# A first slice in quarters on two queues, and a hold ahead of the second halves

**Profile.** The page is one execution under the profiler, slowest core; times in us unless marked ns, Lnnn a source line. Parts: engine busy times, 40 slices in busy tenths (PEclk is TensorE's granted clock), DMA queues, the critical chain, the costliest instruction groups (busy, mean ns, idle before and its releaser), DMA issues.

```text
span 179.2 us, 3244 instructions; the slowest of 8 cores (177.7 to 179.2 us)
## 1 busy us (share of the span) xinstructions
PE 167.4 (93%) x1121; PEld 155.4 (87%) x1121; DVE 134.7 (75%) x193; ACT 77.2 (43%) x113; POOL 22.9 (13%) x27
## 2 busy tenths in 40 slices
PE   0298999999999999999999999999999999999992
PEld 0298999999999999999999998888888888889882
DVE  0355838549489999999998975889999699991121
ACT  3436914855506680875608118546080530820000
POOL 2506584000210000004300000000230000000000
PEclk9999999999999999999999999999999999999998
DMA  3999999999999799500307994000030012630113
GB/s 76 263 311 305 349 316 356 320 327 324 324 326 319 264 315 256 190 4 4 113 0 238 245 311 148 4 0 2 0 121 0 0 59 92 200 115 6 59 62 115
DMA packets 8111, 30.63 MB, mean 171 GB/s; under 512 B 1312, under 2 KB 1568, under 8 KB 5792
## 3 DMA queue, kind: packets, MB, share of 16 engines
q1 hardware_dynamic: 7056, 27.29, 47.3%
q0 software_dynamic: 1040, 3.15, 6.1%
HBM read 26.23 MB, written 4.19 MB: 170 GB/s over the span
## 4 chain that ended last, share of the span: by engine, by line
PE 84%; DMA 6%; DVE 4%; issue 3%; ACT 1%; POOL 0%; DVEq 0%; ACTq 0%; POOLq 0%
PE acc L718 15%; PE acc L730 15%; PE acc L722 13%; PE acc L750 11%; PE acc L752 11%; PE acc L751 11%; DMA v<-a_ranks,rows_sb 5%; DMA ids_sb<-ids 1%; PE acc L745 1%; PE acc L742 1%; PE acc L743 1%; PE acc L805 1%; PE acc L768 1%; PE acc L771 1%; DVE raw_X L562 1%
## 5 line engine op out<-in xcount | busy, mean ns | idle before, releaser
L718 PE MATMUL acc<-w_hi,x_hi 128*128 128x288 f32 (+1 forms) x240 | 69.0, 290 | 0.0
L730 PE MATMUL acc<-w_hi,x_lo 128*128 128x272 f32 (+1 forms) x240 | 67.8, 284 | 0.0
L722 PE MATMUL acc<-w_lo,x_hi 128*128 128x256 f32 x224 | 62.8, 280 | 0.0
L420 ACT ACTIVATE x_hi<-raw_X 128x1024 fp32r<-128x1024 f32 (+1 forms) x30 | 29.9, 999 | 44.5 <-PE acc L752 25.0
L718 PEld LDWEIGHTS acc<-w_hi,x_hi 128*128 128x128 f32 x240 | 45.3, 189 | 0.0
L730 PEld LDWEIGHTS acc<-w_hi,x_lo 128*128 128x128 f32 x240 | 45.1, 188 | 0.0
L525 DVE TENSOR_TENSOR x_lo<-raw_X,x_hi 128x1024 fp32r<-128x1024 f32 (+1 forms) x30 | 34.3, 1151 | 14.3 <-ACT x_hi L420 14.2
L722 PEld LDWEIGHTS acc<-w_lo,x_hi 128*128 128x128 f32 x224 | 42.1, 188 | 0.0
L530 DVE TENSOR_TENSOR w_lo<-raw_Y,w_hi 128x1024 fp32r<-128x1024 f32 (+1 forms) x30 | 34.3, 1148 | 5.5 <-ACT w_hi L424 5.5
L750 PE MATMUL acc<-w_hi,x_hi 128*128 128x512 f32 x88 | 34.7, 394 | 0.0
L752 PE MATMUL acc<-w_hi,x_lo 128*128 128x512 f32 x88 | 34.5, 392 | 0.0
(11 more groups left out here) (61 smaller groups left out, 120.5 us busy)
## 6 DMA issues: line engine op xcount, KB each, us to landing
raw_X<-xT SPq DMA_DIRECT2D x10, 1024.0 KB, 22.5
raw_Y<-wT SPq DMA_DIRECT2D x8, 1024.0 KB, 19.6
out<-stage SPq DMA_DIRECT2D x15, 256.0 KB, 2.7
raw_X<-first_slices SPq DMA_DIRECT2D x4, 256.0 KB, 5.6
raw_Y<-first_slices SPq DMA_DIRECT2D x4, 256.0 KB, 5.9
raw_X<-second_halves SPq DMA_DIRECT2D x2, 512.0 KB, 10.5
raw_Y<-second_halves SPq DMA_DIRECT2D x2, 512.0 KB, 11.3
out<-stage SPq DMA_DIRECT2D x2, 128.0 KB, 2.3
```

Source lines behind the costliest of these rows:

```text
L420: nc.scalar.activation(x_hi[:, g % 2, k:k + n], what, COPY).then_inc(x_hi_done, 1)
L718: nc.tensor.matmul(acc[:, 2 * r + c, n], x_hi[:, g % 2, k, r * P:(r + 1) * P], w_hi[:, g % 2, k, c, n], start=first, stop=False, skip_grou ...
L722: nc.tensor.matmul(acc[:, 2 * r + c, AC:AC + SUB], x_hi[:, g % 2, k, r * P:(r + 1) * P], w_lo[:, g % 2, k, c * SUB:(c + 1) * SUB], start=F ...
L730: return nc.tensor.matmul(acc[:, 2 * r + c, n], x_lo[:, g % 2, k, r * P:(r + 1) * P], w_hi[:, g % 2, k, c, n], start=False, stop=last, ski ...
```

**Starting point.**

- time, median of 3 runs: 181.08 us (180.76 to 182.0)
- profiled execution: its own time: 180.77 us
- profiled execution: span: 179.2 us
- TensorE (PE) busy: 167.4 us, 93% of the span
- VectorE (DVE) busy: 134.7 us, 75%
- ScalarE (ACT) busy: 77.2 us, 43%
- the chain that ended last: PE 84%, DMA 6%, DVE 4%, issue 3%
- TensorE's idle time by what ended it: w_hi of the first slice 7.9 us; low part of the ranks 0.4 us; a column tile 0.2 us
- DMA, 30.0 to 45.0 us: busy share 0.99, 331 GB/s
- DMA, 60.0 to 100.0 us: busy share 0.50, 150 GB/s

**Task.**

```python
result = jnp.einsum('bsd,od->bso', x, base_weight) + base_bias
A = lora_A_w[adapter_ids]
Bw = lora_B_w[adapter_ids]
h = jnp.einsum('bsd,brd->bsr', x, A)
lora_out = jnp.einsum('bsr,bor->bso', h, Bw)
return x + (result + lora_out)
```

**Patch.** The first slice (k = 0) of X1 and of Y1 comes as two blocks of 128 KB each: X1's from SyncE, Y1's from ScalarE, ahead of its table load. Their splits are made by block, and TensorE multiplies row tiles 0 and 1 with column half 1 first, then row tiles 2 and 3 with column half 0. SyncE waits for slice 2 of X1 ahead of the second halves, and GpSimd's later gathers wait for the first second half of X1 where they waited for the last slice of Y1.

```diff
@@ SyncE
             sp.dma_start(ids_sb[:], ids).then_inc(ids_in, DMA)
-            for k in range(GC):
+            for c in range(2):
+                sp.dma_start(raw["X1"][:, 0, 0, c * SUB:(c + 1) * SUB], quarters[0, c]).then_inc(x_quarter_in[c], DMA)
+            for k in range(1, GC):
                 load_first(k)
 
+            sp.wait_ge(first_in["X1", 2], DMA)
             for h in range(2):
                 load_second(h)
@@ GpSimd
-            gp.wait_ge(first_in["Y1", GC - 1], DMA)
+            gp.wait_ge(half_in["X1", 0], DMA)
@@ ScalarE
+            def x_quarter_high(c):
+                n = slice(c * SUB, (c + 1) * SUB)
+                act.wait_ge(x_quarter_in[c], DMA)
+                nc.scalar.activation(x_hi[:, 0, 0, n], raw["X1"][:, 0, 0, n],
+                                     COPY).then_inc((x_quarter_hi, x_hi_done)[c], 1)
+
+            def w_quarter_high(c):
+                act.wait_ge(w_quarter_in[c], DMA)
+                nc.scalar.activation(w_hi[:, 0, 0, c, AC:AC + SUB], raw["Y1"][:, 0, 0, c * SUB:(c + 1) * SUB],
+                                     COPY).then_inc((w_hi_done, w_quarter_hi)[c], 1)
+
+            for c in (1, 0):
+                act.dma_start(raw["Y1"][:, 0, 0, c * SUB:(c + 1) * SUB], quarters[1, c]).then_inc(w_quarter_in[c], DMA)
             act.wait_ge(probe_cleared, 1)
             nc.scalar.activation(act_probe[:], probe_in[:], COPY)
-            for k in range(GC):
+            x_quarter_high(0)
+            w_quarter_high(1)
+            w_quarter_high(0)
+            x_quarter_high(1)
+            for k in range(1, GC):
@@ VectorE: x_quarter_low and w_quarter_low in the same order
-            for k in range(GC):
+            x_quarter_low(0)
+            w_quarter_low(1)
+            w_quarter_low(0)
+            x_quarter_low(1)
+            for k in range(1, GC):
@@ TensorE, first_group
-                for k in range(last):
+                for pair in ((0, 1), (2, 3)):
+                    c, x_part = 1 - pair[0] // 2, pair[0] // 2
+                    pe.wait_ge((x_quarter_hi, x_hi_done)[x_part], 1)
+                    pe.wait_ge((w_quarter_hi, w_hi_done)[x_part], 1)
+                    for r in pair:
+                        plain(r, 0, c, "hh")
+                    pe.wait_ge((x_quarter_lo, x_lo_done)[x_part], 1)
+                    for r in pair:
+                        plain(r, 0, c, "lh")
+                    pe.wait_ge((w_quarter_lo, w_lo_done)[x_part], 1)
+                    for r in pair:
+                        plain(r, 0, c, "hl")
+                    pe.wait_ge(w_lo_done, 1)
+                    for r in pair:
+                        plain_h_side(r, 0)
+                for k in range(1, last):
@@ host
-            "first_slices": laid(np.stack([xT[0, 0, 0], wT[0, 0, 0]]).transpose(2, 0, 1, 3)),
+            "quarters": laid(np.stack([xT[0, 0, 0, :, 0], wT[0, 0, 0, :, 0]])
+                             .reshape(2, P, 2, SUB).transpose(0, 2, 1, 3)),
+            "first_slices": laid(np.stack([xT[0, 0, 0, :, 1:], wT[0, 0, 0, :, 1:]]).transpose(2, 0, 1, 3)),
```

More of the change, by code:

```diff
@@ L153, in product_of, with lora_kernel @@
     return PRODUCTS[n // RT // GROUPS_OF]
-def lora_kernel(nc, xT, wT, first_slices, second_halves, a_ranks, a_rows, a_late, b_rows, ids, row_mask, out):
+def lora_kernel(nc, xT, wT, quarters, first_slices, second_halves, a_ranks, a_rows, a_late, b_rows, ids, row_mask, out):
     f32, f32r, i32 = mybir.dt.float32, mybir.dt.float32r, mybir.dt.int32
@@ L194, in lora_kernel @@
         acc = ctx.enter_context(nc.psum_tensor("acc", [P, 8, BANK], f32))
-        first_in = {(name, k): sem(f"first_in_{name}_{k}") for name in ("X1", "Y1") for k in range(GC)}
+        first_in = {(name, k): sem(f"first_in_{name}_{k}") for name in ("X1", "Y1") for k in range(1, GC)}
         half_in = {(name, h): sem(f"half_in_{name}_{h}") for name in ("X1", "Y1") for h in range(2)}
@@ L210, in lora_kernel @@
         probe_cleared = sem("probe_cleared")
+        x_quarter_in = [sem(f"x_quarter_in{c}") for c in range(2)]
+        w_quarter_in = [sem(f"w_quarter_in{c}") for c in range(2)]
+        x_quarter_hi = sem("x_quarter_hi")
+        w_quarter_hi = sem("w_quarter_hi")
+        x_quarter_lo = sem("x_quarter_lo")
+        w_quarter_lo = sem("w_quarter_lo")
         cols_cleared = sem("cols_cleared")
@@ L291, in load_first @@
                 for n, name in enumerate(("X1", "Y1")):
-                    sp.dma_start(raw[name][:, 0, k], first_slices[k, n]).then_inc(first_in[name, k], DMA)
+                    sp.dma_start(raw[name][:, 0, k], first_slices[k - 1, n]).then_inc(first_in[name, k], DMA)
             def store_last(c):
@@ L647, in _, with x_quarter_low, w_quarter_low @@
                 nc.vector.memset(h_cols[:, s, ones].bitcast(f32), 1.0).then_inc(cols_cleared, 1)
-            for k in range(GC):
+            def x_quarter_low(c):
+                n = slice(c * SUB, (c + 1) * SUB)
+                dve.wait_ge((x_quarter_hi, x_hi_done)[c], 1)
+                nc.vector.tensor_tensor(x_lo[:, 0, 0, n], raw["X1"][:, 0, 0, n], x_hi[:, 0, 0, n],
+                                        ALU.subtract).then_inc((x_quarter_lo, x_lo_done)[c], 1)
+            def w_quarter_low(c):
+                n = slice(c * SUB, (c + 1) * SUB)
+                dve.wait_ge((w_hi_done, w_quarter_hi)[c], 1)
+                nc.vector.tensor_tensor(w_lo[:, 0, 0, n], raw["Y1"][:, 0, 0, n], w_hi[:, 0, 0, c, AC:AC + SUB],
+                                        ALU.subtract).then_inc((w_lo_done, w_quarter_lo)[c], 1)
+            x_quarter_low(0)
[3 more added lines that the diff above has]
+            for k in range(1, GC):
                 if k == GC - 1:
@@ L930, in build_program @@
     out = nc.dram_tensor("out", (ROWS, COLS), mybir.dt.float32, kind="ExternalOutput").ap()
-    xT, wT, first_slices, second_halves, a_ranks, a_rows, a_late, ids, row_mask = ins
-    lora_kernel(nc, xT, wT, first_slices, second_halves, a_ranks, a_rows, a_late, b_rows, ids, row_mask, out)
+    xT, wT, quarters, first_slices, second_halves, a_ranks, a_rows, a_late, ids, row_mask = ins
+    lora_kernel(nc, xT, wT, quarters, first_slices, second_halves, a_ranks, a_rows, a_late, b_rows, ids, row_mask, out)
     return nc
```

**Predicted.** TensorE, busy for 93% of the span, was taken as the bound, so only its earlier start could help. The lead was capped by 1.4 us of slack at P2: 181.08 - 1.4 = about 179.7 us, range 178.7 to 181.0.

**After the run.** The kernel now needs 3.3% more time.

The changed kernel takes 187.9 us (median of 4 runs, 186.85 to 190.2); the kernel before, run beside it on the same chip, 181.54 us (4 runs). The ratio is 1.0329 [1.0255, 1.0402]: the change makes the kernel slower by about 3%. The profiled execution took 190.2 us, above the median, so the size of the loss is taken from the timed runs, and its place from this trace together with a second profile of the same kernel further down.

What follows compares the result with a forecast made beforehand.

Steps and rivals of the forecast that it cites:

- The start: Start of the kernel: half-size blocks on two queues put TensorE's first product near 5.9 us, 2.0 us sooner.
- The lead through the first group: Up to the turn of the ranks: gather lands at 11.5 to 12.5, so 1.6 to 2.2 us of lead survive.
- the sum: Whole kernel: 181.08 - 1.4 = about 179.7 us, as everything behind P2 follows TensorE.
- P2's operands: Before P2: it can start at about 33.3, P1 ends near 34.75; 1.4 us of slack, operands perhaps some tenths later.
- The other side: Opposite case: shorter rows and the hold starving the queue bring P2's operands 2 us later; kernel about 181.8 us.

**Why the prediction failed.**

**The main cause.** The wait put into SyncE makes the operands of P2, the second block product, late. Until the third left slice has landed, SyncE sends nothing, so the loads of P2, which stand behind the second halves in the same queue, are issued 4 to 5 us later: the first right-hand block at 14.1 instead of 9.3 us (mean of the cores, second profile of the changed kernel, 186.92 us), on the slowest core at 14.80 instead of 9.51. Its low part is then ready at 36.0 us instead of 33.0 (mean; 38.5 instead of 33.4 on that core). The first product, 1.9 us sooner, buys nothing against that. On that core TensorE waits there for 5.0 us, and behind the wait the granted clock is 0.50 and 0.61 in the two windows up to 44 us, so that P2's first group takes 13.7 us instead of 11.6. P5, the third product, starts there at 64.5 instead of 58.2 us, 6.3 of the 6.6 us by which the core's span is longer (185.4 against 178.8). P2's second right-hand block is late as well (46.6 instead of 42.0 us, mean), and four cores then wait 1.4 us as P5 starts for an output bank that ScalarE had not yet copied out.

Without SyncE's hold the operand was not late, with the blocks alone (33.0) or with GpSimd's wait and the blocks (32.7); with the hold it was late in every kernel (34.1 or more, mean). Put alone into the kernel before, this one wait cost 0.85% (182.62 us against 180.89, 1.0085 [1.0056, 1.0113]). That is under a third of the change's loss on another chip (186.53 us, 1.0286 [1.025, 1.0321]); how the rest comes about is shown only in part. The blocks beside the holds make the operand later still: 36.0 against 34.5 us with the same holds and no blocks, as SyncE sends it at 14.1 instead of 13.1. Why they do, no run shows. And there are the pauses told next: with both holds and no blocks the runs scattered from 181.65 to 191.93 us (median 186.53), and in the profiled one the operand was no later than with SyncE's hold alone (34.5), while the slowest core paused for 4.0 us.

The clock behind the wait was 1.00 as TensorE fell idle and 0.50 as it went on. In the Trainium skill, "TensorE: Matmul & The Clock Gate", Part 1, the throttled clock of 1.2 GHz is the default state, which activity releases and to which an idle TensorE falls back. The trace agrees on that core: the wait cost more than its length, as the 2.1 us of P2's first group show. It doesn't happen behind every wait: on another core of the same execution TensorE waited 3.0 us for the same operand and its clock stayed at 1.00.

**A second loss, on a few cores.** With both holds in, TensorE pauses on some cores between 22 and 34 us with no releaser in the trace, 2 to 7 us in all. This showed on 7 of the 32 cores profiled with both holds and no further wait among GpSimd's gathers, and on none of the 56 others. It made core 1 the slowest of the first profile (188.6 us). What TensorE waits for there no run shows; it stays open. That the holds bring the pauses is not certain either. Executions without a profile have single long cores without any hold: the kernel before once took 187.81 us, with one core at 186.2 and the others at 177.3 to 179.4, and the blocks alone once 191.73 us, with two cores at 188.9 and 190.2. Whether these paused too, no trace shows.

**The start: right.** The prediction put the first product near 5.9 us, 2.0 sooner. It came at 6.3 on the core shown and at 6.2 and 5.8 in the mean of two profiles, 1.6 to 1.9 us sooner. The Trainium skill, "DMA: Bandwidth & Descriptors", "Issuing engines are not separate DMA queues", says that transfers issued by several engines share the same 16 DMA engines, and that a second issuing engine saves issue time alone. The trace agrees within a few per cent: with the blocks on two queues and no hold the DMA engines moved 149 GB/s up to 8 us and 317 from 8 to 16, against 152 and 309 before (mean of the cores).

**The lead through the first group: wrong, the first failed step.** The prediction let 1.6 to 2.2 us of the lead survive up to the turn of the ranks, since their gather, given more bandwidth by the hold, would land at 11.5 to 12.5 instead of 13.90. (A landing at 12.5 would save 1.4 us, not 1.6; the sum does not depend on it.) TensorE was to arrive there near 13.3; in the mean of the cores the turn came at 14.7 and 14.9 in the two profiles, against 15.3 before, 0.6 and 0.4 us sooner. The lead ended at the ranks. 13.90 was the latest landing of the eight cores; in the mean the gather landed at 12.8 before and at 13.0 in both profiles after, so it came no sooner. Before, TensorE reached the turn within 0.2 us of the ranks' low part on one core of eight, the one that the prediction read; on the others it came 0.6 us or more behind it. In the two profiles of the change it stood right behind that low part on seven and on five cores. On the rest the lead went in the pace of the first products: these follow each other every 0.21 us, later ones every 0.12, and the faster pace set in at 11.0 and 11.2 us (mean of the cores) where it set in at 11.6 before, only 0.6 and 0.4 us sooner. So 21 and 23 of the 48 products ahead of the turn ran at the slow pace instead of 18. On the core that became the slowest the first product came 1.3 us sooner, none of the following waited, and the turn came 0.3 us sooner, 1.1 us behind the ranks. Of this core, before and after (second profile), one row at the slow and one at the fast pace; a row holds four products:

```profile
9.63 1.05 PE L805 MATMUL acc<-w_lo,x_hi 128*128 128x256 f32 x4
...
12.38 0.64 PE L805 MATMUL acc<-w_lo,x_hi 128*128 128x256 f32 x4
```

```profile
10.94 1.05 PE L847 MATMUL acc<-w_hi,x_lo 128*128 128x256 f32 x4
...
13.01 0.64 PE L847 MATMUL acc<-w_hi,x_hi 128*128 128x256 f32 x4
```

The slow pace is the one that this core also has behind its wait for P2, where the granted clock reads 0.50. That the clock is what sets it at the start is an inference, since the records of the granted clock begin only as the pace rises. The second group started 0.1 to 0.2 us sooner (22.1 and 22.3 against 22.3, a pause on one core of each profile included), with no wait of TensorE for the second halves. A lead that the prediction counted as 1.4 us of gain was mostly gone before P1 was over. Without the holds it didn't survive either: with the blocks alone the gather landed at 13.9 in the mean, later than with the holds (13.0) or without any change (12.8), and the kernel lost 1.44% (1.0144 [1.0101, 1.0187]), with waits of 1.1 to 1.7 us at the turn on five cores and a clock of about one half behind two of them.

**P2's operands: the mechanism named, its size missed, the second failed step.** The prediction said that P2's operands "may equally come some tenths later, since the hold can leave the queue empty for a moment". They came 2 to 3 us later in the mean and 5.1 on the slowest core. The moment is two terms. From 8 to 16 us the engines of that core moved 268 GB/s instead of 305, and from 16 to 30 us 290 instead of 324; that is 0.3 and 0.5 MB less. And more stood ahead of the operand: 8.67 MB had been moved when it landed at 34.6 us, against 8.16 MB by 30.0 before, where it had landed by then. About half of the 0.5 MB are GpSimd's gathers (1.03 MB instead of 0.80). At the mean of 251 GB/s the 8.16 MB alone take 32.5 us, an estimate that puts 2.5 us on the lower rate and the other 2.1 on what came in between. The slack against which this counts was also smaller than the 1.4 us of the sum: between the operand and P2's start lay 1.2 us on the core that was read, 1.0 in the mean and 0.6 on the core that became the slowest.

**The other side: the right place, the wrong price.** The sentence on the other side had the operands 2 us late and the kernel at about 181.8 us. Late operands were what happened; the price left out what follows a wait. P2 started 2.6 us later in the mean of the second profile, P5 4.5 us later, so 1.9 us more were lost behind P2's start, through the lower clock and the later blocks. And it priced one delay for all cores, where the time is the slowest core's.

**What to carry to other kernels.**

A wait put into an engine that issues loads delays everything that stands behind it in program order, not only the transfers that it is meant to hold (here the first block of P2 by 4 to 5 us at issue): follow its queue to the first operand whose slack is smaller than the hold. Before counting a head start, look for the next fixed arrival, here the ranks, and at the pace of the first products: TensorE began 1.9 us sooner and was at the turn 0.4 us sooner. A lead that ends in a wait of a microsecond or two can cost more than it brought, since the clock may be halved behind the wait. And with eight cores price the latest core, not the mean: here P2's operand came at 33.8 us on one core and at 38.5 on another in the same execution.

**What was not expected of the hardware.**

TensorE can stand still for 3.2 us with no semaphore to name, while the DMA engines are busy at 99%; in the pauses it starts a few instructions and then nothing, and starts again after about 0.7 to 0.9 us or a multiple of it. One core out of eight can do so in an execution in which the others don't.

Behind a wait of 1.6 us at the turn the granted clock was 0.57 for 4 us, in which 22 products ran instead of the 34 of the next 4 us. On a second core of that execution the clock fell behind a wait of 1.7 us too, while on three with waits of 1.1 to 1.3 us, and on one that had waited 3.1 us for a slice, it stayed at 1.00. That a short wait would be followed by this was in no estimate. The chips also differ: the same kernel before took 181.38 and 180.89 us on two chips with a clock of 1.00, and 189.33 us on one that granted it mostly 0.91 to 0.94, where the blocks alone measured 1.0035 instead of 1.0144.
